# Tap sums by adding transfers, and six first-layer batches in pairs

### What is the reference?

```python
h = relu(layernorm(x))                       # per batch: 512 x 256
c = relu(bn1(conv1d(h.T, conv1_w)))          # 1 tap: the "first layer", 256 x 256
c = bn2(conv1d(c, conv2_w, pad=8))           # 17 taps, 256 x 256 each
x_conv = relu(c + h.T).T
s = h @ w_se.T + b_se
A = exp(-squared_distance(s, s)) * adj
x_nmp = A @ relu(h @ w_msg.T + b_msg)
out = x + gru(concat(x_conv, x_nmp), h)
```

### What does the change do?

The sums of tables are formed by transfers that GpSimd issues and that add to what lies in SBUF. `gbc` is loaded once from memory and gets three adding transfers, each waited for by GpSimd before it issues the next, in between the normalisations of batches 3 to 7; `pair` is loaded and gets one. The two later contents of `gbc`, and each `tap_sum` but the first, are a copying and an adding transfer. VectorE keeps the first `tap_sum` only. Batches 0 to 5 of group 0 run their first layer in pairs: a matmul's 512 columns are half of the positions of two batches, and ScalarE writes the two batches' values side by side.

```diff
+        def pe_conv1_two(pe, j):
+            pe.wait_ge(hl_ready, j + 2)
+            for half in range(2):
+                for ob in range(KD):
+                    wait(pe, y1_ready, KD * (j + half - 1) + ob + 1)
...
+                        last = nc.tensor.matmul(c1p[ob][:, :, :].rearrange("p r c -> p (r c)").rearrange("p (q n) -> p q n", q=2),
+                                                w[:, k, ob * P:(ob + 1) * P], beside(h, j, k, half),
+                                                start=(i == 0), stop=(i == len(pairs) - 1))
+                    last.then_inc(c1_ready, 1)
+        def act_y_two(act, j):
...
+                    to = ys[0][:, j // QB, :, ob, QB:QB * (1 + E)].rearrange("p c (r q) -> p c r q", q=QB)
+                    nc.scalar.activation(to[:, :, rows, j % QB:j % QB + 2],
+                                         c1p[ob][:, :, :].rearrange("p r c -> p (r c)")
+                                         .rearrange("p (q r c) -> p c r q", q=2, c=PHASES),
...
-        def dve_tap_sum(dve, p):
+        def dve_first_tap_sum(dve):
+            firsts, seconds = tap_views(0)
+            dve.wait_ge(gbc_added, 16 * FIRST_ADDS)
+            nc.vector.tensor_tensor(tap_sum[:, :, :], firsts, seconds, ALU.add).then_inc(tap_summed, 1)
+        def pool_first_gbc_add(pool, i):
+            if i == 0:
+                pool.wait_ge(gbc_loaded, 16)
+            else:
+                pool.wait_ge(gbc_added, 16 * i)
+            pool.dma_start(gbc[:, :, :], io["conv2_w"][:, (1, 8, 9)[i]:16 if i else 8:2, :], accum_op=ALU.add).then_inc(gbc_added, 16)
+        def pool_pair_add(pool):
+            pool.wait_ge(pair_copied, 16)
+            pool.dma_start(pair[:, :, :], io["conv2_w"][:, 8:16, :], accum_op=ALU.add,
+                           max_dma_last_dim=4 * KD * D).then_inc(pair_added, 16)
+        def pool_gbc_sum(pool, p):
...
+        def pool_tap_sum(pool, p):
             firsts, seconds = tap_views(p)
-            if p in (9, 18):
-                dve.wait_ge(tap_rest, p - 6)
-                t = even if p == 9 else odd
-                nc.vector.tensor_tensor(gbc[:, :, :], t[:, 0::2, :], t[:, 1::2, :], ALU.add).then_inc(gbc_ready, 1)
...
-            nc.vector.tensor_tensor(tap_sum[:, :, :], firsts, seconds, ALU.add).then_inc(tap_summed, 1)
+            pool.dma_start(tap_sum[:, :, :], firsts).then_inc(sum_copied, 16)
+            pool.wait_ge(sum_copied, 16 * s)
+            pool.dma_start(tap_sum[:, :, :], seconds, accum_op=ALU.add).then_inc(sum_added, 16)
...
@@ sync
             tap_table_load(1)
+            sp.dma_start(gbc[:, :, :], io["conv2_w"][:, 0:8:2, :]).then_inc(gbc_loaded, 16)
...
+            sp.dma_start(pair[:, :, :], io["conv2_w"][:, 0:8, :]).then_inc(pair_copied, 16)
@@ gpsimd
                 pool_rows(pool, j)
...
+                if 3 <= j < 3 + FIRST_ADDS:
+                    pool_first_gbc_add(pool, j - 3)
+            pool_pair_add(pool)
...
+                if g == 0 and p % 3 == 0 and p + 3 < NLEAF:
+                    if p + 3 in (9, 18):
+                        pool_gbc_sum(pool, p + 3)
+                    pool_tap_sum(pool, p + 3)
@@ scalar
-                if i >= 4:
+                if i in (5, 7, 9):
+                    act_y_two(act, i - 5)
+                if i >= G + 2:
                     act_y_out(act, i - 4)
@@ vector
                     tap_scale()
-                    dve_tap_sum(dve, 0)
+                    dve_first_tap_sum(dve)
...
-                    v.tensor_tensor(pair[:, :, :], even[:, :, :], odd[:, :, :], ALU.add).then_inc(s["pairs_ready"], 1)
...
-                    v.tensor_tensor(gbc[:, :, :], pair[:, 0::2, :], pair[:, 1::2, :], ALU.add).then_inc(gbc_ready, 1)
...
-                        if (p + 3) % 3 == 0 and p + 3 < NLEAF:
-                            dve_tap_sum(dve, p + 3)
@@ tensor
-                if i >= 3:
+                if i in (4, 6, 8):
+                    pe_conv1_two(pe, i - 4)
+                if i >= G + 1:
                     pe_conv1(pe, i - 3)
```

More of the change, by code:

```diff
@@ L275, in convolution_phase @@
         tap_summed, tap_high, tap_rest = map(sem, ("tap_summed", "tap_high", "tap_rest"))
+        gbc_loaded, gbc_copied, gbc_added, pair_copied, pair_added, sum_copied, sum_added = map(sem, (
+            "gbc_loaded", "gbc_copied", "gbc_added", "pair_copied", "pair_added", "sum_copied", "sum_added"))
+        FIRST_ADDS = 3
         tap_out = [sem(f"tap_out{i}") for i in range(WRING)]
@@ L376, in act_first_h_out @@
             act.wait_ge(turn_ready, KD * (j + 1))
-            wait(act, c1_ready, KD * (j - XRING + 1))
+            wait(act, c1_ready, KD * (2 * (j // 2) + 2 - XRING))
             nc.scalar.activation(hh_of(j)[:, :, :], flat, ACT.Relu).then_inc(hh_ready, 1)
@@ L445, in pe_conv1 @@
                 last.then_inc(c1_ready, 1)
+        HALF = N // 2
+        beside = lambda t, j, k, half: t[:, j % XRING:j % XRING + 2, :, :].rearrange("p i g w -> p i (g w)")\
+            [:, :, k * N + half * HALF:k * N + (half + 1) * HALF]
+        def pe_conv1_two(pe, j):
[3 more added lines that the diff above has]
+                    wait(pe, y1_ready, KD * (j + half - 1) + ob + 1)
+                    pairs = [(w, h, k) for k in range(KD) for w, h in ((w1h, chs), (w1h, cls), (w1l, chs))]
+                    for i, (w, h, k) in enumerate(pairs):
+                        last = nc.tensor.matmul(c1p[ob][:, :, :].rearrange("p r c -> p (r c)").rearrange("p (q n) -> p q n", q=2),
[3 more added lines that the diff above has]
+        def act_y_two(act, j):
+            if j == 0:
+                act.wait_ge(pad_ready, 1)
+            for half in range(2):
+                rows = slice(half * E // 2, (half + 1) * E // 2)
+                for ob in range(KD):
+                    act.wait_ge(c1_ready, KD * (j + half) + ob + 1)
+                    to = ys[0][:, j // QB, :, ob, QB:QB * (1 + E)].rearrange("p c (r q) -> p c r q", q=QB)
+                    nc.scalar.activation(to[:, :, rows, j % QB:j % QB + 2],
+                                         c1p[ob][:, :, :].rearrange("p r c -> p (r c)")
+                                         .rearrange("p (q r c) -> p c r q", q=2, c=PHASES),
+                                         ACT.Relu, bias=conv1_bias[:, ob:ob + 1], scale=conv1_scale[:, ob:ob + 1])\
+                        .then_inc(y1_ready, 1)
         def act_y_out(act, j):
@@ L675, in tap_views @@
             return firsts, seconds
-        def dve_tap_sum(dve, p):
-            firsts, seconds = tap_views(p)
-            if p in (9, 18):
-                dve.wait_ge(tap_rest, p - 6)
-                t = even if p == 9 else odd
-                nc.vector.tensor_tensor(gbc[:, :, :], t[:, 0::2, :], t[:, 1::2, :], ALU.add).then_inc(gbc_ready, 1)
-            if p // 3 in (0, 3, 6):
-                dve.wait_ge(gbc_ready, p // 9 + 1)
-            wait(dve, tap_rest, p - 2)
-            nc.vector.tensor_tensor(tap_sum[:, :, :], firsts, seconds, ALU.add).then_inc(tap_summed, 1)
+        def dve_first_tap_sum(dve):
+            firsts, seconds = tap_views(0)
+            dve.wait_ge(gbc_added, 16 * FIRST_ADDS)
+            nc.vector.tensor_tensor(tap_sum[:, :, :], firsts, seconds, ALU.add).then_inc(tap_summed, 1)
@@ new lines, in pool_gbc_sum @@
+        def pool_gbc_sum(pool, p):
+            first_tap = 0 if p == 9 else 8
+            pool.wait_ge(tap_rest, p - 6)
+            pool.dma_start(gbc[:, :, :], io["conv2_w"][:, first_tap:first_tap + 8:2, :]).then_inc(gbc_copied, 16)
+            pool.wait_ge(gbc_copied, 16 * (p // 9))
+            pool.dma_start(gbc[:, :, :], io["conv2_w"][:, first_tap + 1:first_tap + 8:2, :], accum_op=ALU.add)\
+                .then_inc(gbc_added, 16)
+        def pool_tap_sum(pool, p):
+            firsts, seconds = tap_views(p)
+            s = p // 3
+            pool.wait_ge(tap_rest, p - 2)
+            if s in (1, 2):
+                pool.wait_ge(pair_added, 16)
+            if s in (3, 6):
+                pool.wait_ge(gbc_added, 16 * (FIRST_ADDS + p // 9))
+            pool.dma_start(tap_sum[:, :, :], firsts).then_inc(sum_copied, 16)
+            pool.wait_ge(sum_copied, 16 * s)
+            pool.dma_start(tap_sum[:, :, :], seconds, accum_op=ALU.add).then_inc(sum_added, 16)
@@ L697, in act_tap_high @@
             act.wait_ge(s["w2_scaled"], 1)
-            act.wait_ge(gbc_ready, 1 + (p >= 9) + (p >= 18))
-            act.wait_ge(tap_summed, p // 3 + 1)
+            act.wait_ge(gbc_added, 16 * (FIRST_ADDS + p // 9))
+            if p < 3:
+                act.wait_ge(tap_summed, 1)
+            else:
+                act.wait_ge(sum_added, 16 * (p // 3))
+            if 3 <= p < 9:
+                act.wait_ge(pair_added, 16)
             wait(act, prod_ready, 2 * (p - WRING + 1))
@@ L731, in sp_tap_load @@
             sp.dma_start(ring_row(leaf % WRING)[:, 0:n], taps_dram[p, :, 0:n]).then_inc(tap_in[leaf % WRING], 16)
```

(10 more changed lines are left out.)

### What did one profiled run look like?

The page is one execution under the profiler, slowest core; times in us unless marked ns, Lnnn a source line. Parts: engine busy times, 40 slices in busy tenths (PEclk is TensorE's granted clock), DMA queues, the critical chain, the costliest instruction groups (busy, mean ns, idle before and its releaser), DMA issues.

```text
span 1927.3 us, 27271 instructions
## 1 busy us (share of the span) xinstructions
PE 1858.5 (96%) x8996; PEld 911.0 (47%) x8996; DVE 1567.2 (81%) x2073; ACT 1043.5 (54%) x1425; POOL 294.9 (15%) x283
## 2 busy tenths in 40 slices
PE   4889999999999999989999999999999999999997
PEld 2334444444444444534454545455454545545453
DVE  7799988787878689858888888888888888888884
ACT  6647864475448413555555555555555555555552
POOL 4100000000000000012222131222212131221212
PEclk9999999999999999989999999999999999999999
DMA  6333336443634473374363544535353443536341
GB/s 241 102 120 142 126 121 224 137 134 135 223 122 141 139 204 106 102 189 85 70 127 66 107 89 87 109 76 120 65 117 79 99 97 78 118 68 124 70 88 22
DMA packets 264634, 224.85 MB, mean 117 GB/s; under 512 B 142213, under 2 KB 224922, under 8 KB 264314
## 3 DMA queue, kind: packets, MB, share of 16 engines
q1 hardware_dynamic: 249258, 194.26, 40.7%
q10 hardware_dynamic: 14848, 29.36, 4.2%
q0 software_dynamic: 464, 0.40, 0.2%
HBM read 157.39 MB, written 66.59 MB: 116 GB/s over the span
## 4 chain that ended last, share of the span: by engine, by line
PE 55%; DVE 0%; ACT 0%; POOL 0%; POOLq 0%; issue 0%; DVEq 0%; ACTq 0%
PE pg L1884 38%; PE px L1935 9%; PE pu L1912 4%; PE pu L1902 2%; PE pu L1925 2%; POOL al L1553 0%; DVE mg L1776 0%; POOLq L1389 0%; ACT L1636 0%; ACT ah L1641 0%; DVE mg L1773 0%; ACT lin_right L1623 0%; ACT sf L1620 0%; ACT sf L1619 0%; DVE nn L1717 0%
## 5 line engine op out<-in xcount | busy, mean ns | idle before, releaser
L574 PE MATMUL kpair<-chs,wring 128*128 128x512 f16 x1984 | 603.2, 381 | 11.9 <-DVE work_room L615 6.9
L574 PE MATMUL kpair<-cls,wring 128*128 128x512 f16 x992 | 377.1, 380 | 0.0
L574 PEld LDWEIGHTS kpair<-chs,wring 128*128 128x128 f16 x1984 | 192.8, 97 | 248.9 <-issue 15.1
L1553 POOL TENSOR_TENSOR al<-ex,ah 128x512 f16<-128x512 f32 x128 | 163.7, 1279 | 699.3 <-ACT ah L1641 699.3
L1884 PE MATMUL pg<-nh,y_room 128*128 128x512 f16 x768 | 259.8, 379 | 0.1
L1884 PE MATMUL pg<-ch,y_room 128*128 128x512 f16 x768 | 259.8, 379 | 0.0
L488 ACT ACTIVATE chs<-work_room 128x1048 f16<-128x1048 f32 (+1 forms) x104 | 112.1, 1078 | 253.5 <-PE kpair L574 206.4
L1788 DVE SCALAR_TENSOR_TENSOR ex<-ex,mask_t 128x512 f32<-128x512 f32 x128 | 138.0, 1078 | 49.4 <-ACT ex L1636 45.2
L1641 ACT ACTIVATE ah<-ex 128x512 f16<-128x512 f32 x128 | 80.6, 630 | 174.7 <-DVE ex L1788 171.0
L574 PEld LDWEIGHTS kpair<-cls,wring 128*128 128x128 f16 x992 | 96.7, 98 | 114.9 <-issue 2.6
L1884 PE MATMUL pg<-cl,y_room 128*128 128x512 f16 x384 | 145.5, 379 | 0.0
(11 more groups left out here) (290 smaller groups left out, 3231.4 us busy)
## 6 DMA issues: line engine op xcount, KB each, us to landing
wring<-tap_scratch SPq DMA_DIRECT2D x57, 512.0 KB, 3.5
wring<-tap_scratch SPq DMA_DIRECT2D x24, 768.0 KB, 4.3
conv_scratch<-y_room ACTq DMA_DIRECT2D x8, 2048.0 KB, 11.7
spare<-h_scratch SPq DMA_DIRECT2D x32, 512.0 KB, 4.9
spare<-in_adj SPq DMA_DIRECT2D x64, 256.0 KB, 6.4
out_t<-in_x SPq DMA_DIRECT2D x128, 128.0 KB, 3.0
xc_t<-conv_scratch SPq DMA_DIRECT2D x32, 512.0 KB, 8.5
adj_t<-in_adj SPq DMA_DIRECT2D x64, 256.0 KB, 7.0
```

The costliest lines, as they stand in the source:

```text
L574: last = nc.tensor.matmul(kp[(2 * leaf + ob) % KRING][:, :, :], w[:, t, k, ob * P:(ob + 1) * P], x[:, :, k, t * QB:(t + E) * QB], start=(i ...
L1553: nc.gpsimd.tensor_tensor(al[m % 2][:, :], ex[m % 2][:, :], ah[m % 2][:, :], ALU.subtract)\
```

### How fast was the old version?

| what | value |
|---|---|
| time, median of 3 runs | 1931.08 us |
| profiled execution, its own time | 1929.1 us |
| its span, first to last instruction | 1927.3 us |
| TensorE matmul busy | 1858.5 us (96%) |
| VectorE busy | 1567.2 us (81%) |
| ScalarE busy | 1043.5 us (54%) |
| GpSimd busy | 294.9 us (15%) |
| DMA moved | 224.85 MB, mean 117 GB/s |
| mean granted TensorE clock | 0.990 |

### What did the forecast say?

VectorE's sums were taken to bound the middle of the first phase, with TensorE nearly always busy in the leaves. Gains of 2 + 1 + 2.5 = 5.5 us off 1931.1 gave 1925.6 us, range 1916 to 1936.

### Faster or slower?

Slower: a run takes 0.75% more time than it did.

The changed kernel took 1944.42 us (median of 4 runs, 1943.39 to 1944.82), the kernel before 1930.29 us (4 runs, 1927.23 to 1931.26): a ratio of 1.0075, with a 95% interval of 1.0063 to 1.0087. That is 14 us slower, outside the range that was forecast.

A forecast was written before the change was run, and what follows sets the result against it.

The forecast's parts named there:

- the prediction counted 2 us gained: First phase: 6.7 us of sums leave VectorE, most given back to the serial chain on GpSimd; 2 us kept.
- VectorE's 4.41 and 2.28 us sums: Middle of first phase: pair-table sum delays batch 5's statistics, GpSimd waits 6.44 us; with the four-way sum, 6.7 us leave.
- The adding transfer, put at 7 to 8 us: First phase: a 1 MB adding transfer with its issue, estimated from a plain 768 KB transfer landing in 4.3 us.
- The chain that was to end at 53 to 56 us: GpSimd, first phase: three serial adding transfers from about 30 us, done about when the first tap sum ran before.
- The prediction's other side: Adding transfers of 12 us or more delay batches 5, 6 and first tap sum; about 1939 us; slower's chance 0.23.
- The pairing, counted as 1 us gained: First-layer writes on ScalarE: some 0.3 us less for each of twelve, but batch 4's work moves later; 1 us counted.
- The leaves: Group 0's leaves: eight tap sums and two table sums leave VectorE; 2.5 us of a 4.2 us stall counted.
- the 4.2 us stall behind VectorE: Group 0's leaves: TensorE's one stall behind VectorE's queued work, the only part that can go; 2.5 us of it counted.
- The slack claimed for the tap sums: Group 0's leaves: the transfers there were said to have several leaves of slack.

### Why was the prediction wrong?

The main cause of the 14 us is the transfers that make the first two tables of tap sums. With these two tables summed by VectorE again and everything else of the change kept, the kernel took 1932.38 us instead of 1944.42, which is what the pairing of first-layer batches by itself costs (1933.01 us against 1929.12). The transfers act in the first 84 us, before the convolution's first product, through two waits that stand beside each other: ScalarE waits 7.4 us for the store of batch 0's h (the normalised input), which is queued behind 3 MB of new loads, and GpSimd waits for adding transfers before it may normalise the next batch. With the loads moved behind the stores and nothing else, the kernel took 1948.07 us; with two of the three adding transfers for the first table left out and nothing else, 1942.85 us; with both edits, 1933.60 us.

Two steps of the prediction failed here: the time of an adding transfer was put too low, and the new plain loads ahead of the stores were counted at nothing. By the ratios (1.0075 against 1.0013) the first two tables cost some 12 us, where the prediction counted 2 us gained.

- **What bounds the first phase.** It was said that VectorE's 4.41 and 2.28 us sums bound the middle of the phase. The wait was read rightly: with both waits for transfers taken out, batch 5 was normalised at 36.3 us instead of 40.8. But nothing of this reached the end of the phase: the first product came at 78.0 us there, against 75.9 with the pairing alone and the sums on VectorE. So that taking the sums off VectorE gains anything is not shown by any run.
- **The adding transfer, put at 7 to 8 us: the term that was mis-sized.** It was scaled from a plain 768 KB transfer that landed in 4.3 us. The three 1 MB adding transfers took 13.7, 9.2 and 9.5 us, the first of them beside other loads, and 17.3 us in the kernel in which the whole 2 MB load of the pair table ran beside it. The chain that was to end at 53 to 56 us (three times 7 to 8 us from 30 us on is 51 to 54) ended near 63. The prediction's other side, adding transfers of 12 us or more with some 1939 us as the result and a chance of 0.23 for slower, came near this: the mechanism of the serial chain was named there, though only the first transfer passed 12 us, and the queue was missing. That the adding itself makes a transfer slow is not shown by the landing times: two plain copies of 1 MB that GpSimd issued later, beside other loads and stores, took 10.3 and 11.0 us. The Trainium skill, "DMA: Bandwidth & Descriptors", section "Anatomy of one DMA — SWDGE (gpsimd) path", fits a transfer issued by GpSimd with about 2.0 us plus its bytes over 436 GB/s. Worked out from that page of the Trainium skill, an estimate for 1 MB is 4.4 us; the adding transfers of this trace took two to three times as long, and the measurement decides.
- **What was not counted: the queue.** The prediction priced the adding transfers and nothing of the plain loads before them. These put 3 MB ahead of the h stores at a time when the DMA engines were already 89% busy (20 to 30 us, before); after the change they were full until 40 us, and a store issued at 24.2 us held ScalarE until 38.7 us. The Trainium skill, "DMA: Bandwidth & Descriptors", section "Issuing engines are not separate DMA queues", says that transfers run on the same 16 engines whichever engine starts them. The run with the loads moved behind the stores agrees: beside a 2 MB load from SyncE's queue, GpSimd's adding transfer took 17.3 us.
- **The pairing, counted as 1 us gained, cost 3.9 us.** The gain per write was there (0.8 us a write, from 1.1), but a pair has two accumulators for four products in turn, so ScalarE waits for TensorE: 6.4 us against 0.9. The pairing alone is 0.10 to 0.29% slower. That the turns are what costs this is read from the trace; no run removed them.
- **The leaves (the convolution's products after the first phase), counted as 2.5 us gained, gave nothing that could be measured.** The pairing with the later sums by transfers (ratio 1.0013, 1.0003 to 1.0022) does not differ from the pairing alone (1.0019, 1.0010 to 1.0029). In the changed kernel's trace the 4.2 us stall behind VectorE became two of 2.5 us, and VectorE waits for a load of x shortly before each; the first of these waits:

```profile
119.95 1.41 DVE L304 BATCH_NORM_STATS2 bst<-side 128x6 f32<-128x256 f32 x4 [4.09 <-DMA side<-in_x]
```

That load was in flight beside GpSimd's copy for the second content of the table `gbc` (issued at 108.16 us), with the DMA engines full from 110 to 120 us. The slack claimed for the tap sums themselves was there: no wait of TensorE is put down to them.

A part of the first phase's loss is clock. From 30 to 50 us the granted clock was 0.71 and 0.66 of full speed, against 1.00 and 0.83 before. Behind TensorE's waits of 7.5, 2.5 and 4.0 us most of the next dozen first-layer matmuls took 0.63 us (the 1.2 GHz level); behind a wait of 1.2 us they took 0.38 (2.4 GHz). The lower clock came with the waits and was not taken apart from them.

### What carries over to other kernels?

Before work moves from an engine to transfers, look at the DMA engines' share in that very stretch and at what stands behind the new transfers in the same queue: a store that frees a buffer is as much on the path as the data itself. Where one resource feeds two waits that stand beside each other, removing one can show little (here 1948.07 and 1942.85 us against 1944.42, and 1933.60 with both removed); test both together before either is acquitted. A wait that goes in the middle of a phase is worth only what reaches the phase's end. Shorter instructions on an engine (here 0.8 us a write instead of 1.1) help little if the new order makes it take turns with another engine.

### What did the runs show of the hardware?

In the first phase an adding transfer of 1 MB from memory into SBUF took 8.5 to 9.7 us with few other transfers in flight, and 13.6 to 19.0 us beside loads of 1 to 2 MB; one of 2 MB took 15.9 to 20.2 us. Plain loads of 2 MB landed in 10.0 to 14.0 us in the same crowded stretch, and plain transfers of 768 KB in 4.3 us (the median over the whole kernel). A full stretch of plain transfers moved 386 GB/s (20 to 30 us). With one adding transfer nearly alone in flight (47 to 53 us) the DMA engines were as busy, at a share of 0.99, and moved 172 GB/s. No run timed an adding transfer with nothing beside it.
